# An attention stage and a linear-attention stage, with the loops over layers and passes written out

**Profile.** The page is one execution under the profiler, slowest core; times in us unless marked ns, Lnnn a source line. Parts: engine busy times, 40 slices in busy tenths (PEclk is TensorE's granted clock), DMA queues, the critical chain, the costliest instruction groups (busy, mean ns, idle before and its releaser), DMA issues. The chain is left out here.

```text
span 4004.3 us, 104912 instructions
## 1 busy us (share of the span) xinstructions
PE 3529.4 (88%) x39640; PEld 2752.3 (69%) x39640; DVE 2578.8 (64%) x6838; ACT 1705.0 (43%) x3438; POOL 901.3 (23%) x781
## 2 busy tenths in 40 slices
PE   4999999999999998899578988888888888886998
PEld 3767676767677776788456666666666666665887
DVE  4555555555565555787766666666766667666887
ACT  2555555555555555333233333333333333322332
POOL 3222232223232232000012222222222222221000
PEclk9999999999999999999799999999999999997999
DMA  2000000000000000000000000000000000000000
GB/s 86 26 27 24 26 24 26 22 27 24 28 22 26 24 23 18 1 1 0 13 15 2 2 16 2 16 2 2 16 2 2 16 2 2 2 2 1 1 0 21
DMA packets 38329, 59.48 MB, mean 15 GB/s; under 512 B 6960, under 2 KB 16688, under 8 KB 37552
## 3 DMA queue, kind: packets, MB, share of 16 engines
q1 hardware_dynamic: 37936, 53.78, 4.0%
HBM read 18.10 MB, written 2.10 MB: 5 GB/s over the span
## 5 line engine op out<-in xcount | busy, mean ns | idle before, releaser
L662 ACT ACTIVATE a_prob<-a_s,a_shift,a_scale 128x128 f32<-128x128 f32 (+3 forms) x512 | 312.0, 613 | 485.4 <-DVE a_shift L745 485.3
L1194 ACT COPY t_num<-t_n 128x512 f32<-128x512 f32 x96 | 56.3, 586 | 649.7 <-PE t_n L1005 649.7
L1542 ACT ACTIVATE ffn_silu<-ffn_ps_g 128x512 f32<-128x512 f32 x272 | 161.3, 599 | 381.9 <-PE ffn_ps_g L1492 369.8
L944 POOL TENSOR_TENSOR t_rstd<-t_var_eps,minus_half 128x4 f32<-128x4 f32 x96 | 97.6, 1017 | 1002.7 <-DVE t_var_eps L1256 1002.7
L1485 PEld LDWEIGHTS ffn_ps_y<-moe_down,ffn_hidden 128*128 128x128 f32 x2176 | 282.1, 191 | 40.0 <-issue 18.5
L1005 PE MATMUL t_n<-t_mixed,t_v_pad 128*32 128x64 f32 x6144 | 199.4, 230 | 123.1 <-ACT t_phi_q L1190 95.2
L1485 PE MATMUL ffn_ps_y<-moe_down,ffn_hidden 128*128 128x128 f32 x2176 | 288.1, 275 | 15.9 <-DVE ffn_acc L1646 15.9
L1005 PEld LDWEIGHTS t_n<-t_mixed,t_v_pad 128*32 128x32 f32 x6144 | 163.3, 116 | 171.1 <-issue 171.1
L1646 DVE SCALAR_TENSOR_TENSOR ffn_acc<-ffn_ps_y,ffn_combine,ffn_acc 128x128 f32<-128x128 f32 x960 | 269.7, 345 | 9.0 <-DVE ffn_acc L1646 1.9
L742 DVE TENSOR_REDUCE a_neg_max<-a_s 128x2 f32<-128x256 f32 (+3 forms) x256 | 208.8, 816 | 72.5 <-PE a_s L565 70.0
L1658 DVE TENSOR_TENSOR ffn_hidden<-ffn_silu,ffn_ps_u 128x512 f32<-128x512 f32 x272 | 185.5, 684 | 105.2 <-ACT ffn_silu L1542 74.5
(11 more groups left out here) (209 smaller groups left out, 8837.3 us busy)
## 6 DMA issues: line engine op xcount, KB each, us to landing
a_k_swap<-a_k_own SPq DMA_DIRECT2D x128, 128.0 KB, 2.1
a_y_swap<-a_y_own SPq DMA_DIRECT2D x128, 128.0 KB, 2.0
a_staged<-in_pairs SPq DMA_DIRECT2D x8, 384.0 KB, 3.3
t_next<-in_t_w SPq DMA_DIRECT2D x12, 256.0 KB, 3.0
t_next_rows<-in_t_rows SPq DMA_DIRECT2D x6, 448.0 KB, 4.4
x<-in_x SPq DMA_DIRECT2D x8, 256.0 KB, 5.4
out<-x SPq DMA_DIRECT2D x1, 2048.0 KB, 8.7
t_next_sq<-in_t_sq SPq DMA_DIRECT2D x6, 256.0 KB, 2.6
```

The lines of the kernel that those rows point to most:

```text
L662: nc.scalar.activation(prob[c % 2][h][:, 0:(c + 1) * P], ps[f"s{h}"][:, 0:(c + 1) * P], ACT.Exp, bias=shift[:, k:k + 1], scale=scale[slot. ...
```

**Starting point.**

| What | Value |
|---|---|
| median of 3 runs | 3992.89 us |
| the profiled execution | 4006.08 us, span 4004.3 us |
| instructions in the trace | 104912 |
| first attention stage, 60 to 1600 us | PE busy 1436.65 of 1540.00 us, granted clock 0.98 |
| transformer stage, 1920 to 3660 us | PE busy 1460.29 of 1740.00 us, granted clock 0.92 |
| instruction queues, whole span | 303 packets with 4.96 MB, 90 packets with 0.74 MB |
| all DMA queues | 59.48 MB, mean 15 GB/s |

**Task.**

```python
x = X                                            # (8, 512, 128)
x = x + attn_a(layernorm(x), w_qkv, w_kvkv, w_out, b_out)
x = x + ffn(layernorm(x), ...)                   # 16 experts, 8 chosen, and a shared one
x = x + attn_b(layernorm(x), Wq, ..., be2)       # a whole 6-layer transformer
x = x + ffn(layernorm(x), ...)

def attn_a(X):                                   # 16 heads of 64, chunks of 128
    q, k, v = split(X @ w_qkv); kk, vk = split(X @ w_kvkv)[:2]
    SK = cumsum_over_tokens(outer(kk, vk)) + S0  # state carried from chunk to chunk
    Qn = q applied to SK / (norm(SK) + 1e-8)
    out = softmax(causal(rotary(Qn) @ rotary(k).T / 8)) @ v
    return out @ w_out + b_out

def attn_b(x):                                   # 6 layers, 16 heads of 8
    for l in range(6):
        q, k, v = x @ Wq + bq, x @ Wk + bk, x @ Wv + bv
        Qp, Kp = phi(q), phi(k)                  # exp(u - n), exp(-u - n)
        a = causal_linear_attention(Qp, Kp, v) @ Wo + bo
        h1 = layernorm(x + a)
        x = layernorm(h1 + relu(h1 @ W1 + bf1) @ W2 + bf2)
    return x
```

**Modification.** The inner loop over pairs of passes becomes a Python loop over passes 1 to 5, and the outer loop over layers becomes a Python loop over all layers. The order of the steps, the operations, the buffers and the semaphores stay. Every layer number and sequence number is now a Python integer, so every semaphore count and every address is a constant, and no branch is left in these two stages, apart from a transformer stage loop on the DMA queue's engine (SP, 6 iterations that load weights) and the closing addition. Each engine's program for the two stages is longer: 64 passes and 48 passes stand in line.

```diff
-UNROLLED = 2
 STAGES = ("a", "ffn", "b", "ffn")
...
         weights_out(l, slot(1, 1, final=final))
-        with e.Fori(0, (B - 4) // UNROLLED) as tn:
-            for u in range(UNROLLED):
-                z = tn * UNROLLED + (1 + u)
-                run(slot(z, (1 + u) % 2), {"in": z + 1, "next": z + 2, "out": z - 1})
-        run(slot(B - 3, 1), {"in": B - 2, "next": B - 1, "out": B - 4})
+        for z in range(1, B - 2):
+            run(slot(z, z % 2), {"in": z + 1, "next": z + 2, "out": z - 1})
         run(slot(B - 2, 0, build=None if final else l + 1), {"in": B - 1, "next": B, "out": B - 3})
...
-    with e.Fori(0, plan.LAYERS - 1) as l:
-        layer(l, False)
-    layer(plan.LAYERS - 1, True)
+    for l in range(plan.LAYERS):
+        layer(l, l == plan.LAYERS - 1)
```

**Effect.** New time over old: 0.9823, so faster.

The changed kernel takes 3928.28 us (median of 4 runs, 3919.25 to 3930.86) beside 3995.4 us of the kernel before: ratio 0.9823, 95% interval 0.9808 to 0.9839, so 67 us less.

The account below looks back on a forecast made before the run. TensorE was taken to bound both stages. Holes at backward jumps (54 us), other issue time (5 us) and register arithmetic (3 us) gave about 62 us off 3993 us: 3931 us, range 3895 to 3985 us.

Parts of the forecast that it names:

- The main step: Both stages: branches taken out show as TensorE idle time at a pass's first matmul; 54 us should go.
- The holes at the jumps: TensorE, first matmul of a pass: six holes, 21.6 us, in the first stage, ten, 32.4 us, in the transformer stage, go.
- The other issue time in the transformer stage: TensorE's 20.7 us of issue in front of t_n, in part missing records; a quarter, 5 us, estimated to go.
- Register arithmetic: Arithmetic ahead of waits on ScalarE and VectorE goes, which may shorten the 95.2 us a little; 3 us counted.
- the 2.1 us per pass: Transformer stage: TensorE's wait per pass for ScalarE's feature map, 95.2 us in all; the change leaves that chain.
- Straight code keeps up: TensorE, passes 5 to 8 of each layer, already in line: fetching straight code keeps up, no hole but 0.22 us.
- The pass spacing of 32.52 us: Two in-line passes among 5 to 8 follow each other at 32.52 us, offered as evidence that fetching keeps up.
- The feared stall of 1 us per pass: Engines fetch never-reused code throughout; 1 us stalls on 112 passes, 50 us more, 4043 us; slower by over 0.3%: chance 0.11.

**Why the prediction was right.**

The forecast was 62 us less, 3931 us: 54 us for holes of TensorE at backward jumps, 5 us for other issue time, 3 us for register arithmetic. Measured were 3928.28 us, 67 us less. The main step was right; other terms were mis-sized, wrong in sign or left out, and that the total came so close is in part luck.

The main cause is TensorE's own far backward jumps. With TensorE's program alone written out the kernel took 3914.1 us against 3996.7 us; with every other engine's written out and TensorE's left in loops it took 3997.5 us, no gain at all. Seventy added jumps over a few instructions on TensorE cost nothing, so it is the distance: the code of a layer, or of two passes of the transformer stage, is fetched again while TensorE stands. At each of the 16 holes a packet of 16384 bytes of TensorE's instruction queue starts within 0.65 us of the start of the hole, and the first matmul follows 1.7 to 2.2 us after the packet's end. The queue moved 4.96 MB in all with loops and 4.90 MB written out.

**The holes at the jumps, 21.6 + 32.4 = 54 us.** Right in place and size. After the change no hole of this kind is left. Holes are at outer jumps in both stages and at inner jumps in the transformer stage alone. Two passes of the first stage have about 790 records of matmuls and weight loads, and the inner jump over them shows no hole; two passes of the transformer stage have about 1930, waits and register instructions not counted, and the jump over them leaves a hole of 3.0 us and more. Behind the first no packet of code is fetched in the next two passes, behind the second eight. Length alone does not decide it, though: with a prefetch hint on the closing branches five of the six inner jumps of the transformer stage left no hole and fetched nothing for two passes, over the same 1930 records. The Trainium skill, "Runtime: NRT & Kernel Launch", section "Instruction fetch mechanics", says that a taken branch whose target is not in the current window of two pages, of 256 instructions each, must wait for a DMA fetch, and gives TensorE an instruction memory of 2048 instructions. The wait for a fetch the trace shows, at 16 of 16 holes; the two sizes do not both fit it. A window of 512 instructions does not, as the jump over 790 records fetched nothing and left no hole; 2048 instructions are contradicted by no jump here.

**The other issue time in the transformer stage, of which a quarter, 5 us, was counted.** Mis-sized. It was put down in part to lost records; it was real. With similar stalls at the next operation it made 25.0 us in 15 stalls, and 8.3 us are left: 16.7 us gained, not 5. Shorter holes of the same stage grew from 3.2 to 10.2 us, so 9.7 us net. With the inner loop alone written out 5.5 us of stalls were left, so these are a later price of the inner jumps. Most fall in or right behind the densest run of the stage, eight small matmuls in each 0.11 us. They too are late instructions: each of the 15 ends 1.2 to 1.6 us after a packet of TensorE's instruction queue does.

**The clock, which the sum left out.** It is the largest term that was missed. Behind a hole of the first stage TensorE ran some 5 us at its lower level, at a granted clock of 0.50, with matmuls 0.43 us apart for 0.23 us. From the first matmul behind the hole to the next one that waits for a_probT it took 5.42 us (480.11 to 485.53 us of the trace), where an ordinary pass takes 4.0 us for the same work, a wait of 0.70 us included: 1.4 us net. Part of it hid a wait that is there now, so the six first-stage passes with a jump, 28.3 us in the mean, became 23.9 us, 4.4 us less each, of which the hole was 3.6 us: 5.0 us over the six beyond the holes. In the transformer stage one pass behind a jump took 32.05 us at a granted clock of 0.91, beside 30.65 us at 1.00, again 1.4 us; others took up to 33.7 us at 0.88. Over the 47 passes, before and after (length, then busy time and count by engine, granted clock, DMA share, GB/s):

```profile
1992.36:3547.03 1554.67, 1360.03 (x22321) 1035.99 (x22321) 1043.50 (x2821) 600.55 (x964) 382.87 (x326) 0.95 0.02 6
1970.39:3466.22 1495.83, 1336.44 (x22320) 1022.38 (x22320) 1041.77 (x2820) 599.85 (x964) 383.86 (x326) 0.97 0.02 7
```

The same matmuls were busy 23.6 us less, the mean granted clock rising from 0.95 to 0.97. The Trainium skill, "TensorE: Matmul & The Clock Gate", Part 1, says that the clock has just the two levels of 1.2 and 2.4 GHz and depends on how busy TensorE has been; the trace agrees in the two spacings, 0.43 and 0.23 us, with granted clocks of 0.50 and 1.00, and in that the low stretch follows the hole.

**Register arithmetic, counted as 3 us of gain.** Wrong in sign. The wait for ScalarE's feature map stayed (95.2 and 96.1 us; the 2.1 us per pass that the prediction named is the longest of the 47, the mean is 2.0), and the ordinary first-stage pass grew from 23.22 to 23.38 us, mostly as a longer wait for ScalarE's a_probT (39.7 to 55.6 us in all). With only the outer loop written out, looped passes with register counts took 23.22 us and written-out ones with constants 23.38 us in the same run. Over the 57 first-stage passes with no jump 5.7 us were lost net, as a few of them had been longer before.

**Waits that the holes had hidden, left out.** Where a layer of the transformer stage begins, ScalarE copies weights before it hands over the tokens. TensorE used to arrive late by its hole; now it waits 1.4 us for them. Beside the stage's first one such waits were two with 3.6 us and are six with 8.6 us: 5.0 us given back.

**Straight code keeps up: right for the first stage, too smooth for the other.** The pass spacing of 32.52 us that was given as proof held a wait of 2.07 us for ScalarE, which every pass has, a hole of 0.44 us and a pass at a granted clock of 0.95; a clean pass of that kernel takes 30.65 us. After the change stalls of 8.3 us and shorter holes of 10.2 us remain in the 47 passes, 0.4 us for each. The feared stall of 1 us per pass did not come.

The sum on the traces' scale: in the first stage -21.6 (holes) - 5.0 (clock, net) + 5.7 (ordinary passes) = -20.9 us, all of the measured change. In the transformer stage -32.4 (holes) - 16.7 (stalls) + 7.0 (shorter holes) + 5.0 (uncovered waits) + 1.9 (other waits) - 23.6 (busy time, by the clock) = -58.8 us of the measured -58.9 us. So the forecast of 62 us was too low by 28.6 us of clock (5.0 net and 23.6) and 4.7 us of stalls, and too high by 8.7 us for register arithmetic and ordinary passes and by 6.9 us of waits: 79.7 us, beside 79.8 us between the two traces. The timed medians lie only 67 us apart, 13 us less than the two profiled executions. That a term of 28.6 us was left out and the measured 3928 us still stands next to the forecast of 3931 us is luck: the errors have opposite signs, and the profiled execution of before lay 11 us above its median.

**What to carry to other kernels.**

Count what a loop body holds on the engine that sets the pace. A jump back over a short body is free; one over a body as long as two passes of the transformer stage costs about 3 us of hole, 1.4 us or more of slow clock behind it, and some stalls later. Whether such a hole is a fetch can be read from the trace: look for a packet of the engine's instruction queue at its start. And add the slow clock to the price: behind holes and stalls it was 28.6 us here, beside 54 us of holes. Write out the loops of that engine alone first: here this gave the whole gain, and the loops of the other engines could stay.

When a hole closes, look at what it hid, and take constants for no gain in themselves: measure the steady pass.

**What the runs showed of the hardware that was not expected.**

- Constant semaphore counts and addresses made a first-stage pass 0.16 us longer (23.22 to 23.38 us), half from TensorE's program (23.32 us alone), half from the others' (23.29 us alone). The reason is open.
- A prefetch hint on both closing branches left the six holes of the first stage at 21.2 us, cleared five of ten in the transformer stage, and brought a new stall there of 11.1 us in five places: ratio 0.9971. Where it worked, two passes of about 1930 records ran again with no packet of code fetched, and TensorE's queue moved 4.23 MB for 4.96 MB.
- TensorE's instruction queue moved as much for the written-out program as for the looped one (4.90 and 4.96 MB), that of the others more (1.02 and 0.74 MB).
- Straight code has stalls too: in the transformer stage, written out, six with 8.3 us, each ending 1.2 to 1.5 us after a packet of code did.
- Writing out the outer loop alone left the transformer stage at 1550.3 us of 1554.7 us, as its inner holes grew up to 4.25 us; the inner loop alone brought it to 1513.6 us.
